# A fused attention and spectral kernel: three groups of edge windows regrouped into two, and the folded keys' chain moved to GpSimd

### What does this kernel compute?

```python
xp = jnp.pad(xn, ((0, 0), (0, pad_h), (0, pad_w), (0, 0)))      # 16x16 -> 28x28
qkv = xw.reshape(Bw, N, C) @ qkv_w + qkv_b                       # N = 14 * 14, 12 heads of 16
attn = jnp.einsum('bhnd,bhmd->bhnm', q * scale, k)
rel_h = jnp.einsum('bnhwc,hkc->bnhwk', rq, Rh)
rel_w = jnp.einsum('bnhwc,wkc->bnhwk', rq, Rw)
attn = attn + rel_h[..., :, None] + rel_w[..., None, :]
attn = jax.nn.softmax(attn, axis=-1)
out = jnp.einsum('bhnm,bhmd->bhnd', attn, v)
out = out @ proj_w + proj_b
...
h = jax.nn.gelu(h @ fc1_w + fc1_b, approximate=False)
x = x + (h @ fc2_w + fc2_b)
```

### Which lines change?

The six units of edge work (slot and tile) form two groups of three in place of three of two, so that a layer has 14 groups. The inverses are spread by VectorE beside a column that stays zero, so that GpSimd multiplies by the inverse alone and its multiplications by a mask are gone. In the folded keys' chain the sums and the last additions are on GpSimd, and turn, maximum, Exp, Ln and turn back stand later in the order of VectorE and ScalarE; all three `edge` calls stand ahead of the chain. ScalarE loads one set of tables, which holds Exp and Ln. TensorE's first transposes wait for the identity alone and not for `slot_cols` too.

```diff
-GROUPS += [(slot, EDGES) for slot in range(SLOTS)]
+GROUPS += [(third, EDGES) for third in range(UNITS // PER_GROUP)]
...
+def key_tiles(b):
+    return 2 if b < EDGES else PER_GROUP
+def steps_of_group(n):
+    return 2 * key_tiles(GROUPS[n][1])
...
-ROW_STEPS = dict(right_copied=1, low_copied=1, turned=1, largest=2, shifted=2, raised=1, summed=2, logged=1, scaled=1, filled=PADS, back=1)
+def edge_ready(n):
+    return 2 * unit_slot(units(n)[-1]) + 2
+PAD_PARTS = ((0, 1), (1, 0), (1, 1))
+ROW_STEPS = dict(right_copied=1, low_copied=1, turned=1, largest=2, based=PADS, shifted=3, raised=1, sixes=2, threes=1, pairs=1, summed=1, logged=1, paired=PADS, filled=1, back=1)
...
+        m.recip = sb("recip", [128, 2, 2, -(-MAIN_KEYS // 32), 2])
+        m.edgerecip = sb("edge_recip", [128, 2, PER_GROUP * 4, 2])
...
                 def shift_pads():
                     pool.wait_ge(edge_rows, edge_row(l, "largest"))
+                    for n, (part_h, part_w) in enumerate(PAD_PARTS):
+                        pool.tensor_tensor(m.padbase[:, n], m.padmax[:, :, 0, part_h], m.padmax[:, :, 1, part_w], ALU.add).then_inc(edge_rows, 1)
+                    pool.wait_ge(edge_rows, edge_row(l, "based"))
+                    pool.tensor_scalar(m.padbase[:], m.padbase[:], 4.0, None, ALU.mult).then_inc(edge_rows, 1)
                     rel = m.edgeT[:, :, 0:2 * WIN].rearrange("k n (d i) -> k n d i", d=2)
                     for part, at in enumerate((slice(0, EDGE), slice(EDGE, WIN))):
                         least = m.padmax[:, :, :, part].unsqueeze(3).broadcast_to([128, PAD_BLOCKS, 2, at.stop - at.start])
                         pool.tensor_tensor(m.padexp[:, :, :, at], rel[:, :, :, at], least, ALU.subtract).then_inc(edge_rows, 1)
+                def sum_pads():
+                    pool.wait_ge(edge_rows, edge_row(l, "raised"))
+                    e = m.padexp
+                    pool.tensor_tensor(m.padsum[:, :, :, 0], e[:, :, :, 0], e[:, :, :, 1], ALU.add).then_inc(edge_rows, 1)
+                    pool.tensor_tensor(e[:, :, :, 2:8], e[:, :, :, 2:8], e[:, :, :, 8:14], ALU.add).then_inc(edge_rows, 1)
+                    pool.wait_ge(edge_rows, edge_row(l, "sixes"))
+                    pool.tensor_tensor(e[:, :, :, 2:5], e[:, :, :, 2:5], e[:, :, :, 5:8], ALU.add).then_inc(edge_rows, 1)
+                    pool.wait_ge(edge_rows, edge_row(l, "threes"))
+                    pool.tensor_tensor(e[:, :, :, 2], e[:, :, :, 2], e[:, :, :, 3], ALU.add).then_inc(edge_rows, 1)
+                    pool.wait_ge(edge_rows, edge_row(l, "pairs"))
+                    pool.tensor_tensor(m.padsum[:, :, :, 1], e[:, :, :, 2], e[:, :, :, 4], ALU.add).then_inc(edge_rows, 1)
                 def pad_rows():
-                    pool.wait_ge(edge_rows, edge_row(l, "scaled"))
-                    for n, (part_h, part_w) in enumerate(((0, 1), (1, 0), (1, 1))):
-                        pool.tensor_tensor(m.edgeT[:, :, PAD_ROW + n], m.padlog[:, :, 0, part_h], m.padlog[:, :, 1, part_w], ALU.add).then_inc(edge_rows, 1)
+                    pool.wait_ge(edge_rows, edge_row(l, "logged"))
+                    for n, (part_h, part_w) in enumerate(PAD_PARTS):
+                        pool.tensor_tensor(m.padrow[:, n], m.padlog[:, :, 0, part_h], m.padlog[:, :, 1, part_w], ALU.add).then_inc(edge_rows, 1)
+                    pool.wait_ge(edge_rows, edge_row(l, "paired"))
+                    rows = m.edgeT[:, :, PAD_ROW:PAD_ROW + PADS].rearrange("k n r -> k r n")
+                    pool.tensor_tensor(rows, m.padrow[:], m.padbase[:], ALU.add).then_inc(edge_rows, 1)
...
                 def divide(n):
                     slot, b = GROUPS[n]
-                    cols, ring = weighed_cols(b), n % 2
+                    ring = n % 2
                     pool.wait_ge(s.inverted, inverses_turned(n))
-                    own = c["slot_cols"][:, SLOTS + slot:SLOTS + slot + 1]
-                    o, part, inverse = m.o[:, ring, 0:cols], m.part[:, ring, 0:cols], m.inverse[:, ring, 0:cols]
-                    if b < EDGES:
-                        places = [inner(m.oT[:, slot // 2])[:, b]]
-                        split = lambda ap: [ap.rearrange("k (r w) -> k r w", r=WIN)]
-                    else:
-                        places = [p for e in range(2) for p in pieces(m.oT[:, slot // 2], e)]
-                        split = lambda ap: [p for e in range(2) for p in in_pieces(ap[:, EDGE_REAL * e:EDGE_REAL * (e + 1)], e)]
-                    if slot == 2:
-                        for to, of, by in zip(places, split(o), split(inverse)):
-                            ins = pool.tensor_tensor(to, of, by, ALU.mult)
-                        ins.then_inc(s.weighed, 1)
+                    if b == EDGES:
+                        divide_edges(n, ring)
+                        return
+                    to, shape = inner(m.oT[:, slot // 2])[:, b], lambda ap: ap[:, 0:MAIN_KEYS].rearrange("k (r w) -> k r w", r=WIN)
+                    o, part, inverse = shape(m.o[:, ring]), shape(m.part[:, ring]), shape(m.inverse[:, ring])
+                    if slot != 1:
+                        pool.tensor_tensor(to, o, inverse, ALU.mult).then_inc(s.weighed, 1)
                         return
                     pool.tensor_tensor(part, o, inverse, ALU.mult).then_inc(s.divided, 1)
                     pool.wait_ge(s.divided, divided(n))
-                    if slot == 0:
-                        for to, of in zip(places, split(part)):
-                            ins = pool.tensor_scalar(to, of, own, None, ALU.mult)
-                        ins.then_inc(s.weighed, 1)
-                        return
-                    pool.tensor_scalar(part, part, own, None, ALU.mult).then_inc(s.divided, 1)
-                    pool.wait_ge(s.divided, divided(n) + 1)
-                    for to, of in zip(places, split(part)):
+                    pool.tensor_tensor(to, to, part, ALU.add).then_inc(s.weighed, 1)
+                def divide_edges(n, ring):
+                    o, part, inverse = by_units(m.o[:, ring]), by_units(m.part[:, ring]), by_units(m.inverse[:, ring])
+                    for at, u in enumerate(units(n)):
+                        slot, e = divmod(u, 2)
+                        if slot == 1:
+                            added = at, e
+                            ins = pool.tensor_tensor(part[:, at], o[:, at], inverse[:, at], ALU.mult)
+                            continue
+                        for to, of, by in zip(pieces(m.oT[:, slot // 2], e), in_pieces(o[:, at], e), in_pieces(inverse[:, at], e)):
+                            ins = pool.tensor_tensor(to, of, by, ALU.mult)
+                    ins.then_inc(s.divided, 1)
+                    pool.wait_ge(s.divided, divided(n))
+                    at, e = added
+                    for to, of in zip(pieces(m.oT[:, 0], e), in_pieces(part[:, at], e)):
                         ins = pool.tensor_tensor(to, to, of, ALU.add)
                     ins.then_inc(s.weighed, 1)
-                edge(0)
+                for slot in range(SLOTS):
+                    edge(slot)
                 shift_pads()
-                edge(1)
-                pad_rows()
                 for n in range(N_GROUPS):
                     divide(n)
-                    if n == 1:
-                        edge(2)
+                    if n == 0:
+                        sum_pads()
+                    elif n == 1:
+                        pad_rows()
...
-                            turn(l, n, 0, quarter(STEPS, q))
+                            turn(l, n, 0, quarter(steps_of_group(n), q))
...
-                        load_table(ACT.Exp)
+                        act.preload_act_table_set("natural_log_exp_and_others")
...
-                    if n == 0:
-                        act.wait_ge(edge_rows, edge_row(l, "shifted"))
-                        run(m.padexp[:], m.padexp[:], ACT.Exp, scale=4.0).then_inc(edge_rows, 1)
-                    elif n == 1:
-                        act.wait_ge(edge_rows, edge_row(l, "summed"))
-                        run(m.padlog[:], m.padsum[:], ACT.Ln).then_inc(edge_rows, 1)
+                        if pair == 0 and n == 2:
+                            act.wait_ge(edge_rows, edge_row(l, "shifted"))
+                            run(m.padexp[:], m.padexp[:], ACT.Exp, scale=4.0).then_inc(edge_rows, 1)
+                        elif pair == 0 and n == 3:
+                            act.wait_ge(edge_rows, edge_row(l, "summed"))
+                            run(m.padlog[:], m.padsum[:], ACT.Ln).then_inc(edge_rows, 1)
...
-            act.dma_start(c["slot_cols"][:], t["slot_cols"]).then_inc(ident_loaded, 16)
+            act.dma_start(c["slot_cols"][:], t["slot_cols"]).then_inc(columns_loaded, 16)
...
+                    if b < EDGES:
+                        half = VALUE_HALF[slot]
+                        dve.reciprocal(m.recip[:, ring, half, :, half], turned[:, :, HD * (1 - half)]).then_inc(s.inverted, 1)
+                        return
```

(152 more changed lines are left out.)

25 lines of the change are left out of this document (11 added, 14 removed).

### What did one profiled run look like?

The page is one execution under the profiler, slowest core; times in us unless marked ns, Lnnn a source line. Parts: engine busy times, 40 slices in busy tenths (PEclk is TensorE's granted clock), DMA queues, the critical chain, the costliest instruction groups (busy, mean ns, idle before and its releaser), DMA issues.

```text
span 335.3 us, 9323 instructions
## 1 busy us (share of the span) xinstructions
PE 319.6 (95%) x3886; PEld 239.4 (71%) x3886; DVE 190.3 (57%) x457; ACT 143.7 (43%) x312; POOL 102.0 (30%) x215
## 2 busy tenths in 40 slices
PE   6999997999998999999999999799999899999997
PEld 3447686887876439977855769578887644998576
DVE  4473784877867400136674578587785920335572
ACT  3277136554556522024247515655455455002430
POOL 3000553487551049100000066277663104000000
PEclk9599998999999999999999999799999999999999
DMA  7973000000031103020021100000000000000002
GB/s 203 383 269 68 15 7 16 8 10 5 5 86 43 25 0 118 2 70 2 0 96 20 37 4 12 14 9 6 5 4 3 3 0 0 2 0 2 0 2 94
DMA packets 10268, 13.81 MB, mean 41 GB/s; under 512 B 3505, under 2 KB 8337, under 8 KB 10226
## 3 DMA queue, kind: packets, MB, share of 16 engines
q1 hardware_dynamic: 9602, 13.12, 12.5%
q10 hardware_dynamic: 624, 0.09, 0.2%
HBM read 10.95 MB, written 0.79 MB: 35 GB/s over the span
## 4 chain that ended last, share of the span: by engine, by line
PE 86%; DVE 7%; ACT 4%; DMA 2%; issue 1%; ACTq 0%; DVEq 0%
PE banks L1034 13%; PE banks L1006 12%; PE banks L1128 10%; PE banks L1146 9%; PE banks L962 6%; PE banks L1054 6%; PE banks L925 6%; PE banks L896 3%; PE banks L1312 2%; PE banks L885 2%; PE banks L1159 2%; PE banks L1206 2%; PE banks L938 2%; DMA slot_cols<-in_slot_cols 2%; ACT arena L1398 1%; PE banks L1176 1%
## 5 line engine op out<-in xcount | busy, mean ns | idle before, releaser
L1398 ACT ACTIVATE arena<-banks 128x392 f32<-128x392 f32 (+1 forms) x120 | 50.0, 469 | 44.0 <-PE banks L1034 44.0
L1585 DVE TENSOR_REDUCE negmax<-banks 128x4 f32<-128x784 f32 (+1 forms) x52 | 46.7, 897 | 17.5 <-PE banks L1006 17.0
L1006 PE MATMUL banks<-attention_arena 32*128 32x196 f32 x384 | 50.7, 365 | 0.9 <-DVE negmax L1581 0.4
L1034 PE MATMUL banks<-attention_arena 32*128 32x196 f32 x384 | 48.8, 351 | 0.4 <-ACT arena L1398 0.4
L1034 PE MATMUL banks<-attention_arena,keys 32*128 32x196 f32 x384 | 45.7, 332 | 0.0
L1006 PE MATMUL banks<-keys,attention_arena 32*128 32x196 f32 x384 | 45.5, 331 | 0.0
L1034 PEld LDWEIGHTS banks<-attention_arena 32*128 32x128 f32 x384 | 31.5, 191 | 7.0 <-issue 5.2
L1128 PE MATMUL banks<-yT,fc 128*128 128x512 f32 (+1 forms) x96 | 33.3, 607 | 0.0
L1006 PEld LDWEIGHTS banks<-keys,attention_arena 32*128 32x128 f32 x384 | 33.0, 190 | 0.0
L1034 PEld LDWEIGHTS banks<-attention_arena,keys 32*128 32x128 f32 x384 | 33.0, 190 | 0.0
L1006 PEld LDWEIGHTS banks<-attention_arena 32*128 32x128 f32 x384 | 29.9, 190 | 3.7 <-DVE negmax L1581 1.9
(11 more groups left out here) (181 smaller groups left out, 583.2 us busy)
## 6 DMA issues: line engine op xcount, KB each, us to landing
fc<-in_fc SPq DMA_DIRECT2D x2, 768.0 KB, 5.0
fc<-in_fc SPq DMA_DIRECT2D x2, 576.0 KB, 5.6
attention_arena<-negmaxT SPq DMA_DIRECT2D x68, 1.0 KB
rel<-in_rel SPq DMA_DIRECT2D x2, 448.0 KB, 5.9
x_tok<-in_x SPq DMA_DIRECT2D x4, 192.0 KB, 4.4
inverse<-in_inverse SPq DMA_DIRECT2D x1, 768.0 KB
inverse<-in_space_back SPq DMA_DIRECT2D x1, 768.0 KB, 3.9
qkv<-in_qkv SPq DMA_DIRECT2D x1, 576.0 KB, 3.8
```

Of the source, the lines that this page charges most:

```text
L1006: ins = mm(o, asking, asked, start=not with_rel, stop=bool(with_rel))
L1034: last = mm(m.bank[4 + j][key_rows(b), cols * tile:cols * (tile + 1)], keys_of(slot, b, j, tile)[with_rel], queries_of(slot, b, j, tile)[w ...
L1398: run(m.probsT[keys, n % P_RING, j, 0:cols], m.bank[4 + j][keys, 0:cols], ACT.Exp).then_inc(s.probs, 1)
L1585: dve.tensor_reduce(at[rows, 4 * part:4 * part + 4].rearrange("k (j a) -> k j a", a=2), m.banks[rows, 2 * part:2 * part + 2, 0:2 * keys].r ...
```

### What were the times without the change?

| quantity | value |
|---|---|
| time, median of 3 runs (lowest to highest) | 333.75 us (331.46 to 335.4) |
| time of the profiled execution | 337.13 us |
| its span in the profile | 335.3 us |
| granted TensorE clock, mean | 0.98 |
| PE busy | 319.6 us (95%) |
| DVE (VectorE) busy | 190.3 us (57%) |
| ACT (ScalarE) busy | 143.7 us (43%) |
| POOL (GpSimd) busy | 102.0 us (30%) |
| share of the chain that ended last | PE 86%, DVE 7%, ACT 4%, DMA 2%, issue 1% |

### Faster or slower?

The kernel now needs 2.9% less time.

The changed kernel takes 324.36 us (median of 4 runs, 324.19 to 324.73) against 334.57 us (4 runs, 331.46 to 335.73): a ratio of 0.971 with a 95% interval of 0.964 to 0.978, and so 10.2 us less. The span of the profiled execution is 322.6 us at a mean granted clock of 1.00.

A forecast was written before the change was run, and what follows sets the result against it. The prediction took TensorE's order of work to set the pace, at about 3.6 to 3.7 us an iteration. Its terms, 2 x (3.0 + 3.6 - 1.0), gave about 11 us less: 322.5 us, range 317 to 329.

The forecast's parts named there:

- The table loads and the clock behind them: Third iteration of each layer: one table set removes TensorE's 2.3 us wait and about 1.3 us of lower clock, 3.6 us.
- One iteration less: Each layer's groups: one iteration fewer saves 3.6 us, counted as 3.0 us because wider edge groups load VectorE more.
- the rule of the longer group: Two groups' scores side by side on TensorE: the longer sets the time, so iterations last about 3.6 to 3.7 us.
- New waiting for GpSimd: Folded keys' chain: GpSimd's part grows and ScalarE waits for it in order, costing 1.0 us a layer.
- the end of the subtraction: GpSimd's subtraction in the folded keys' chain: estimated to end at 54 to 55 us, about when ScalarE reaches its Exp.
- The masks off the path: Mask multiplications taken from GpSimd: claimed to lie off the path, with no gain counted for them.

### Why the prediction came out as it did

The time, 324.36 us, lies 1.9 us above the forecast 322.5 us. The main cause of the gain is the one set of tables for Exp and Ln, which takes two table loads away from in front of TensorE: with it alone changed, the kernel before took 327.59 us against 334.32 us, two thirds of the 10.2 us. In what follows, "behind the start" means from the first value projection to the end of the profiled execution.

- **The table loads and the clock behind them (forecast 3.6 us a layer): right.** In the kernel before two loads of 1.28 us in front of an Exp held TensorE for 2.3 us, and behind that pause the granted clock read 0.68 for one iteration. With the one set alone the two iterations fell from 6.08 and 5.36 us to 3.78 and 3.88 us, 3.8 us together; over the program behind the start it was 7.3 us (313.0 to 305.7 us), 3.6 us for each layer.
  The Trainium skill, in "ScalarE: Activation LUTs", section "What ACT_TABLE_LOAD costs", gives about 1283 ns for a load and another 1380 ns of drain. The trace agrees with the first, and shows nothing of the second: in the kernel before the first load began 0.01 us after the Exp ahead of it, and Ln began 0.02 us after that load. Its section "Table sets: the hidden batching unit" says that one set holds both functions; the trace agrees, since Exp and Ln run in the changed kernel without a load between them.
- **One iteration less (forecast 3.6 us, counted as 3.0 us a layer): this step failed in its size.** With the groups put back to three, and all else changed, the program behind the start was 2.4 us longer (305.8 against 303.4 us), 1.2 us a layer. The iteration itself saved 3.05 us, but I took the others to stay at 3.6 to 3.7 us, since the longer of two groups that run side by side sets the time. With three units in a group the iterations that touch an edge group took 3.79 to 3.92 us against 3.51 to 3.76 us, and from the fourth to the eighth weighing 0.7 us were given back, of which 0.2 us lie in an iteration of main groups alone. By columns the wide edge group (three tiles of 120 queries) is no longer than a main one (two of 196), so that the rule of the longer group does not account for this. TensorE is busy all through these iterations and has more matmuls to run (100 and 98 records in two of them, against 83 and 87); that their number is the reason is argued from these counts and not tried by itself. And the stretch from the last edge group's weighing to the output projection grew from 7.6 to 8.9 us, because the wider inversion and division stand in front of the projection. I had set 0.6 us against all that; it was 2 us (0.72 + 1.24).
- **New waiting for GpSimd (forecast 1.0 us a layer): it did not come.** GpSimd ended its subtraction 0.3 us before ScalarE came for it and its sums 0.5 us before. Behind the start, the kernel before with one table set and the changed kernel with three edge groups, which differ by the moved chain, the masks and the first wait, take the same 305.7 and 305.8 us. I had put the end of the subtraction at 54 to 55 us, which is 51 to 52 us once the 3 us of start are taken off; it came at 50.9 us, and ScalarE began its Exp at 51.2 us: where I had counted a wait there was 0.3 us to spare.
- **The masks off the path: right.** With the multiplications by a mask put back for the main groups, GpSimd worked 12.4 us more and the program behind the start took 303.2 us against 303.4 us.
- **What the forecast left out: the start.** The profiled execution of the kernel before spent 3 us more ahead of the first value projection than that of the kernel after, at a granted clock of 0.50; it took 337.1 us, longer than the four runs of the comparison (331.5 to 335.7 us). This start is no part of the change: the kernel before with the shorter first wait took the same time as without it (ratio 1.0006, 0.9977 to 1.0035), and two other kernels with the changed wait reached the first value projection at 21.93 and 20.91 us, against 22.30 us before and 19.25 us after. Why all four runs of the changed kernel lie within 0.6 us of each other stays open.

By layer the forecast was 3.0 + 3.6 - 1.0 = 5.6 us and the runs show 1.2 + 3.6 + 0.0 = 4.8 us, or 9.6 us for both, as the traces have it behind the start (313.0 to 303.4 us). The gain of the iteration was put 1.8 us too high and the new waiting 1.0 us too high, and these two errors partly cancel: that the sum came so close is in part luck.

### What carries over to other kernels?

Look for a table load between two instructions that TensorE depends on, and price it with the clock behind it: here a pause of 2.3 us cost another 1.5 us. Before counting a whole iteration for fewer and wider groups, look at what they lengthen: here 3.05 us were saved in a layer and 2.0 us given back, in the iterations that hold the wide groups and in the last one's follow-up work, which came in one piece in front of what needed it. Compare traces from a point behind a start that varies, or a difference of the start is read as the work of the change.

### What did the runs show of the hardware?

The first six matmuls of the projection (128x512 each) took between 2.81 and 5.46 us in six executions, at the same point of the program. In the long ones the warm-up matmuls ahead of them mostly took longer as well (4.29 us with one table set alone, with three groups and with the masks back, against 3.75 us in the kernel after, though 3.95 us before). With one table set alone the granted clock's row read 1.00 over this stretch although the six took 5.21 us:

```profile
12.00:14.00 2.00, 2.00 (x3) 0.67 (x2) 0.59 (x3) 0.98 (x2) 0.00 (x0) 1.00 1.02 413
```

The same two microseconds of the kernel before, with as many matmul records, had a row of 0.50:

```profile
12.00:14.00 2.00, 2.00 (x3) 0.64 (x3) 0.00 (x0) 0.41 (x1) 0.00 (x0) 0.50 0.99 388
```

The six took 5.46 us there, and 2.81 us in the kernel after. The DMA engines were busy all through this stretch in both (shares of 1.02 and 0.99), and in the kernel after as well, so that their traffic does not tell the long starts from the short ones. With one table set alone the trace's record of the clock has no entry ahead of 14.48 us, where it begins with the upper level, just before the six end at 14.86 us; with three edge groups it begins at 13.86 us and the six end at 14.53 us. A row of 1.00 ahead of the first entry is therefore no measurement, and at the start of this program the durations of equal matmuls say more of the level than the row. The trace of the kernel after has no entry at all; that its clock stayed up is read from its iterations, 3.79 us where the kernel before, at recorded 1.00, took 3.83 us.
